# A transformer block with routed experts: the choice of experts spread over four cycles, the rank a chunk later, and the output bias added by TensorE

## The diff under test

- The choice of experts for chunk c - 2 is cut into thirteen parts, done in cycles 4 to 7 of chunk c (it was in cycles 3 and 4).
- The rank and the placing of that choice move to the next chunk: cycle 1 in the first attention (both were in 5), cycles 0 and 1 in the second (they were in 5 and 6). Sends start four (in the second attention three) cycles later. The epilogue gets one more rank, and 26 sends remain for it (22 and 23 before).
- `rows` and `slots` have three buffers (two before).
- One `affine_select` masks both heads of a pair, 512 elements (two of 256 before); PT has 512 columns for a head, of which 384 are used.
- The output bias is no longer added to X by GpSimd: VectorE splits it once into three bf16 parts, and one 128x512 bf16 matmul per chunk adds it in PSUM ahead of the output projection.
- In the first attention the send stands between the two selections of a cycle (it was behind both). In the second the adding of expert rows stands behind the late step (it was ahead of the early one), and the parts of the choice stand ahead of the row maxima.

```diff
-    LAST = [("turn", 1, 0, 7), ("gate_t", 0, -1, 0), ("gate", 0, -1, 1), ("out_t", 0, 0, 2), ("out", 0, 0, 3), ("rank", 0, -1, 4),
+    LAST = [("rank", 0, -2, 4), ("turn", 1, 0, 7), ("gate_t", 0, -1, 0), ("gate", 0, -1, 1), ("out_t", 0, 0, 2), ("out", 0, 0, 3), ("rank", 0, -1, 4),
...
-            self.second.append(Step("query2", g, near, 7) if u % 2 == 0 and near < NCH else Step("rank", 0, c - 2, 7) if u == 5 and c > 1 else None)
+            self.second.append(Step("query2", g, near, 7) if u % 2 == 0 and near < NCH else Step("rank", 0, c - 3, 7) if u == 1 and c > 2 else None)
...
-            self.rank.append(Step("rank", 0, c - 2, 7) if u == 5 and c > 1 else None)
+            self.rank.append(Step("rank", 0, c - 3, 7) if u == 0 and c > 2 else None)
...
-FIRST_SENT = {"a": 2 * UNITS + 6, "b": 2 * UNITS + 7}
+FIRST_SENT = {"a": 3 * UNITS + 2, "b": 3 * UNITS + 2}
+KEPT = 3
+PARTS_A = {4: range(0, 4), 5: range(4, 7), 6: range(7, 9), 7: range(9, 13)}
+PARTS_B = {4: range(0, 3), 5: range(3, 6), 6: range(6, 9), 7: range(9, 13)}
+def parts_at(unit, parts):
+    c, u = divmod(unit, UNITS)
+    return (c - 2, parts[u]) if c > 1 and u in parts else None
+def chosen_of(c):
+    return 13 if c + 2 < NCH else 0
...
-        rows = sb("rows", [P, 2, CT, 2, WIDE])
+        rows = sb("rows", [P, KEPT, CT, 2, WIDE])
...
-                for j in (2 * pair, 2 * pair + 1):
-                    diagonal = PT[:, unit % 2, j, :].rearrange("p (a q) -> p a q", q=P)[:, 0::2, :]
-                    ins = nc.gpsimd.affine_select(out=diagonal, in_=diagonal, pattern=[[0, 2], [1, P]], compare_op=ALU.is_ge, fill=0.0,
-                                                  base=0, channel_multiplier=-1)
-                ins.then_inc(m["masked"], 1)
-            def add_bias(m, w, c, nth):
-                pool.wait_ge(m["ln_ready"], nth)
-                xs = X[:, c * CT:(c + 1) * CT, :]
-                nc.gpsimd.tensor_tensor(xs, xs, w["out_b"][:, :].unsqueeze(1).broadcast_to([P, CT, D]), ALU.add).then_inc(m["biased"], 1)
+                diagonal = PT[:, unit % 2, 2 * pair:2 * pair + 2, :].rearrange("p j (a q) -> p (j a) q", q=2 * P)[:, :, 0:P]
+                nc.gpsimd.affine_select(out=diagonal, in_=diagonal, pattern=[[0, 4], [1, P]], compare_op=ALU.is_ge, fill=0.0,
+                                        base=0, channel_multiplier=-1).then_inc(m["masked"], 1)
...
-                        if c > 1:
-                            pool.wait_ge(kept[n][c % 2], 16 * 2 * CT * (c // 2))
-                        nc.gpsimd.tensor_scalar(rows[:, c % 2, :, :, D:WIDE].rearrange("p t k w -> p (t k) w"), con("ids").unsqueeze(2),
+                        if c >= KEPT:
+                            pool.wait_ge(kept[n][c % KEPT], 16 * 2 * CT * (c // KEPT))
...
                     mask(m, unit, 0)
+                    if sends_at(unit, FIRST_SENT["a"]):
+                        chunk, k = sends_at(unit, FIRST_SENT["a"])
+                        send("a", chunk, range(k, k + 1))
                     if plan.project[unit]:
                         start_rope(plan.project[unit])
                     mask(m, unit, 1)
                     if statistics_a(unit) is not None:
                         root(m, normal_a(unit + 1)[1])
-                    if sends_at(unit, FIRST_SENT["a"]):
-                        chunk, k = sends_at(unit, FIRST_SENT["a"])
-                        send("a", chunk, range(k, k + 1))
-                    if u == 7:
-                        add_bias(m, w, c, norm_b(c))
...
+            def split_bias(m, w):
+                b_ = w["out_b"][:, :]
+                for k in range(3):
+                    own.then(v.tensor_copy(part[k][:, :], b_))
+                    if k < 2:
+                        own.then(v.tensor_tensor(b_, b_, part[k][:, :], ALU.subtract))
+                own.then(v.tensor_scalar(b_, part[0][:, :], ident[:, 0:1], None, ALU.mult))
+                own.then(v.scalar_tensor_tensor(b_, part[1][:, :], ident[:, 1:2], b_, ALU.mult, ALU.add))
+                v.scalar_tensor_tensor(w["out_b_parts"][:, :], part[2][:, :], ident[:, 2:3], b_, ALU.mult, ALU.add).then_inc(m["bias_split"], 1)
...
-                    dve.wait_ge(m["biased"], s.c + 1)
...
-            def choose(values, top, hot):
+            def choose(m, gate_step, parts):
+                c = gate_step.c
+                values = logit[:, c * CT:(c + 1) * CT, :]
                 over_e = lambda ap: ap[:, :].unsqueeze(2).broadcast_to([P, CT, E])
-                own.then(v.tensor_reduce(top[:, :], values, AX, ALU.max))
-                own.then(v.tensor_tensor(work[:, :, :], values, over_e(top), ALU.is_equal))
-                own.then(v.tensor_tensor(work[:, :, :], work[:, :, :], con("prefer").unsqueeze(1).broadcast_to([P, CT, E]), ALU.mult))
-                own.then(v.tensor_reduce(most[:, :], work[:, :, :], AX, ALU.max))
-                own.then(v.tensor_tensor(hot[:, :, :], work[:, :, :], over_e(most), ALU.is_equal))
-            def choose_first(m, s):
-                dve.wait_ge(m["freed_dve"], s.freed)
-                values = logit[:, s.c * CT:(s.c + 1) * CT, :]
-                choose(values, best[0], first_hot)
-                own.then(v.scalar_tensor_tensor(others[:, :, :], first_hot[:, :, :], -3e38, values, ALU.mult, ALU.add))
-            def choose_second(m, c):
-                choose(others[:, :, :], best[1], second_hot)
-                own.did(v.tensor_tensor(gap[:, c * CT:(c + 1) * CT], best[1][:, :], best[0][:, :], ALU.subtract))
-                v.tensor_tensor(chosen_b[:, :, :], first_hot[:, :, :], second_hot[:, :, :], ALU.add).then_inc(m["chosen_ready"], 1)
+                for part_ in parts:
+                    which, k = divmod(part_, 6)
+                    of, top, hot = (values, others[:, :, :])[which % 2], best[which % 2], (first_hot, second_hot)[which % 2]
+                    if part_ == 0:
+                        dve.wait_ge(m["freed_dve"], gate_step.freed)
+                    if part_ == 12:
+                        v.tensor_tensor(chosen_b[:, :, :], first_hot[:, :, :], second_hot[:, :, :], ALU.add).then_inc(m["chosen_ready"], 1)
+                    elif k == 0:
+                        own.then(v.tensor_reduce(top[:, :], of, AX, ALU.max))
+                    elif k == 1:
+                        own.then(v.tensor_tensor(work[:, :, :], of, over_e(top), ALU.is_equal))
+                    elif k == 2:
+                        own.then(v.tensor_tensor(work[:, :, :], work[:, :, :], con("prefer").unsqueeze(1).broadcast_to([P, CT, E]), ALU.mult))
+                    elif k == 3:
+                        own.then(v.tensor_reduce(most[:, :], work[:, :, :], AX, ALU.max))
+                    elif k == 4:
+                        own.then(v.tensor_tensor(hot[:, :, :], work[:, :, :], over_e(most), ALU.is_equal))
+                    elif which == 0:
+                        own.then(v.scalar_tensor_tensor(others[:, :, :], first_hot[:, :, :], -3e38, values, ALU.mult, ALU.add))
+                    else:
+                        own.did(v.tensor_tensor(gap[:, c * CT:(c + 1) * CT], best[1][:, :], best[0][:, :], ALU.subtract))
...
-                        choose_first(m, plan.find("gate", 0, s.c))
-                        choose_second(m, s.c)
+                        choose(m, plan.find("gate", 0, s.c), range(chosen_of(s.c), 13))
...
+                    if plan.second[unit] and plan.second[unit].kind == "rank":
+                        closing(m, w, plan.second[unit], True)
                     if unit + 1 < NCH * UNITS:
                         pair_max(m, unit + 1, 0)
                     if u % 2 == 0 and plan.second[unit]:
                         query_low(unit // 2 + 1)
-                    elif plan.second[unit]:
-                        closing(m, w, plan.second[unit], True)
                     if unit + 1 < NCH * UNITS:
                         pair_max(m, unit + 1, 1)
                     if u % 2 == 0 and plan.second[unit]:
                         key_low(unit // 2 + 1)
                     if plan.close[unit]:
                         closing(m, w, plan.close[unit], True)
-                    if c > 1 and u == 3:
-                        choose_first(m, plan.find("gate", 0, c - 2))
-                    if c > 1 and u == 4:
-                        choose_second(m, c - 2)
-                    if c > 1 and u == 5:
-                        place("a", m, c - 2)
+                    if parts_at(unit, PARTS_A):
+                        chunk, parts = parts_at(unit, PARTS_A)
+                        choose(m, plan.find("gate", 0, chunk), parts)
+                    if u == 1 and c > 2:
+                        place("a", m, c - 3)
+                    if c == 0 and u in (3, 5):
+                        split_bias(att_sems["a" if u == 3 else "b"], layers["a" if u == 3 else "b"])
...
-                    if c and adds_at(unit):
-                        chunk, rows = adds_at(unit)
```

(77 more changed lines are left out.)

## What the kernel has to compute

```python
x = x + attn_a(layernorm(x))   # x: (16, 256, 128) f32; 16 heads of 8, latent 32, rotary
x = x + moe(layernorm(x))
x = x + attn_b(layernorm(x))   # 16 heads of 8, causal
x = x + moe(layernorm(x))      # same expert weights
...
# attention: softmax(causal(q k^T)) v, heads joined, then
return y @ cproj_w.T + cproj_b
# moe: 8 experts, F = 512, two for each token
logits = flat @ gate_w + gate_b
topv, topi = lax.top_k(logits, 2)
topw = softmax(topv)
out_e = gelu(flat @ W1e + b1e) @ W2e + b2e     # weighted by topw, summed
```

## Where the time went without the edit

| | |
|---|---|
| median of 3 executions | 1296.5 us (1281.41 to 1297.41) |
| the profiled execution: its time, its span | 1287.08 us, 1285.3 us |
| busy in the span: PE, PEld | 1080.4 us (84%), 803.1 us (62%) |
| busy: DVE, ACT, POOL | 832.2 us (65%), 657.9 us (51%), 800.6 us (62%) |
| mean granted TensorE clock | 0.895 |
| first and last score matmul of the first attention | 44.6 us, 502.5 us |
| a 128x512 bf16 matmul (L1478), mean | 488 ns |
| add_bias on GpSimd (L614), in the first attention | 1350 ns, one a chunk |

### Profiler output for the unedited kernel

How to read it: one execution, slowest core, us unless ns; L and a number is a source line. 1 busy time by engine, 2 the same in 40 slices (tenths; PEclk the granted TensorE clock), 3 DMA queues, 4 the chain that set the end, 5 groups by cost and what they waited for, 6 DMA issues and landing times.

```text
span 1285.3 us, 31519 instructions
## 1 busy us (share of the span) xinstructions
PE 1080.4 (84%) x11272; PEld 803.1 (62%) x11273; DVE 832.2 (65%) x2174; ACT 657.9 (51%) x1205; POOL 800.6 (62%) x1081
## 2 busy tenths in 40 slices
PE   4699988888888888569999888988999875699991
PEld 3466666666666656349999455655655542499991
DVE  5678878788778765425555567777776654255555
ACT  1276665555555454125555256867677642255550
POOL 1478777787878686525555236768888865255551
PEclk8699988888889887679999979999999987699996
DMA  4420000000000000222222100001000001222226
GB/s 113 128 34 2 2 2 8 10 13 10 10 10 11 10 12 12 61 68 72 70 74 66 53 23 21 14 16 30 21 14 16 14 17 52 71 73 70 72 70 208
DMA packets 68955, 53.06 MB, mean 41 GB/s; under 512 B 20386, under 2 KB 60962, under 8 KB 68834
## 3 DMA queue, kind: packets, MB, share of 16 engines
q1 hardware_dynamic: 56194, 29.77, 8.8%
q0 software_dynamic: 9088, 18.70, 4.3%
q10 hardware_dynamic: 3552, 2.94, 0.9%
HBM read 27.57 MB, written 23.81 MB: 40 GB/s over the span
## 4 chain that ended last, share of the span: by engine, by line
issue 40%; PE 32%; DVE 12%; POOL 5%; DMA 4%; SPq 4%; ACT 2%; DVEq 0%; POOLq 0%; ACTq 0%
PE PS L1810 9%; PE PS L1483 4%; PE PS L1485 3%; PE PS L1484 3%; DMA xg<-expert_in 2%; PE PS L1559 2%; PE PS L1788 2%; DVE M L951 2%; POOL PT L606 2%; PE PS L1541 1%; DVE X L1219 1%; DVE M L950 1%; PE PS L1708 1%; PE PS L1478 1%; POOL expert_in L630 1%
## 5 line engine op out<-in xcount | busy, mean ns | idle before, releaser
L606 POOL TENSOR_SCALAR_AFFINE_SELECT PT<-PT 128x256 f32<-128x256 f32 x512 | 224.4, 462 | 111.2 <-ACT PT L1261 110.3
L1261 ACT ACTIVATE PT<-PS 128x768 f32<-128x768 f32 x256 | 206.9, 808 | 153.0 <-PE PS L1627 91.7
L729 POOL DMA_INDIRECT expert_out<-y_rows,dest x156 | 158.0, 1013 | 163.1 <-DVE y_rows L1174 138.4
L1396 ACT ACTIVATE hid<-PS,b_cols 128x256 f32<-128x256 f32 x312 | 122.5, 475 | 78.2 <-PE PS L1485 71.5
L1810 PE MATMUL PS<-W,hid 128*128 x1248 | 152.2, 275 | 0.1
L630 POOL DMA_INDIRECT expert_in<-rows,slots x128 | 130.5, 1020 | 28.3 <-issue 23.5
L1810 PEld LDWEIGHTS PS<-W,hid 128*128 128x128 f32 x1248 | 146.2, 192 | 0.5 <-issue 0.5
L1559 PE MATMUL PS<-PT,v_aug 128*32 128x256 f32 (+1 forms) x2048 | 117.7, 351 | 4.7 <-POOL PT L606 4.7
L1541 PE MATMUL PS<-causal_b,ident_b 128*128 128x256 bf16 x512 | 105.8, 291 | 18.6 <-DVE q_aug L1052 18.3
L958 DVE TENSOR_REDUCE M<-PS 128x2 f32<-128x256 f32 x128 | 54.1, 423 | 78.6 <-PE PS L1616 78.3
L653 POOL TENSOR_TENSOR straight<-whole,C 128x512 f32<-128x512 f32 x64 | 82.3, 1286 | 28.9 <-ACT whole L1280 28.6
(11 more groups left out here) (261 smaller groups left out, 3221.2 us busy)
## 6 DMA issues: line engine op xcount, KB each, us to landing
xg<-expert_in SPq DMA_DIRECT2D x78, 129.0 KB
got<-expert_out SPq DMA_DIRECT2D x32, 128.0 KB, 2.2
W<-expert_out SPq DMA_DIRECT2D x8, 512.0 KB, 6.9
expert_out<-y_rows,dest POOLq DMA_INDIRECT x156
W<-in_L_ffn_w_dram SPq DMA_DIRECT2D x1, 2048.0 KB, 10.9
expert_in<-rows,slots POOLq DMA_INDIRECT x128
expert_in<-C SPq DMA_DIRECT2D x16, 128.0 KB
out_dram<-X SPq DMA_DIRECT2D x8, 256.0 KB, 3.5
```

What stands on the lines that cost most here:

```text
L606: ins = nc.gpsimd.affine_select(out=diagonal, in_=diagonal, pattern=[[0, 2], [1, P]], compare_op=ALU.is_ge, fill=0.0, base=0, channel_mult ...
L729: nc.gpsimd.indirect_dma_start(out=expert_out, out_offset=bass.IndirectOffsetOnAxis(ap=dest[:, i % 4, b_:b_ + 1], axis=0), in_=y_rows[:, i ...
L1261: s.activation(PT[:, unit % 2, 2 * pair:2 * pair + 2, :], PS[:, 4:6, 0:3 * P], ACT.Exp).then_inc(m["exp_done"], 1)
L1396: ins = s.activation(hid[:, r % 2, k, :], h_bank[r % 2][k // 2][:, k % 2 * ROWS:(k % 2 + 1) * ROWS], ACT.Gelu, bias=b1_cols[:, bass.ds(e * ...
```

## On the chip

The kernel now needs 1.2% less time.

The changed kernel took 1279.03 us (median of 10 runs, 1263.47 to 1281.09) against 1291.87 us before (10 runs, 1281.41 to 1298.57): a ratio of 0.9875 with a 95% interval of 0.9823 to 0.9927, so 1.2% faster (the two medians alone give 0.990). Of the 24 executions of the kernel before that were timed beside the experiments, the eight slow ones (1299.0 to 1311.2 us, at a mean granted clock of 0.881 to 0.895) are left out of their ratios. The profiled execution took 1276.87 us, its span is 1275.1 us, the mean granted clock 0.905 (0.895 before).

A forecast was written before the change was run, and what follows sets the result against it. In the two attentions no engine is full and TensorE is held up in order. Terms 22 + 6 + 3 + 5 - 8 = 28 us off 1296.5 gave about 1268 us, range 1248 to 1289 us in 8 cases of 10.

The forecast's parts named there:

- this step: Attention cycles: with the rank a chunk later, part of TensorE's idle time before it is gained, 22 us.
- The clock: TensorE in the attentions: steadier work keeps its granted clock up, 5 us gained.
- Selection and bias: GpSimd in the attentions: joined selections gain 6 us, bias off GpSimd 3 us; bias matmuls cost 4 us on the path.
- The step that failed: Epilogues of both attentions: four and three more sends at 1051 ns each, costing another 4 us.
- The way to the other side: Choice ahead of row maxima, send ahead of second selection: 0.3 us over a hundred cycles, about 1325 us; slower by over 2%: 0.07.

## Looking back

### Why the prediction was nearly right, and what it missed

It forecast 1268 us from 1296.5, 28 us or 2.2% off, within 1248 to 1289 us. Measured were medians of 1279 us from 1291.9 us, 12.8 us off; the ratio of 0.9875 (0.9823 to 0.9927) says 1.2%. That is inside the range and on the forecast side, with about half of the gain, and within the 2% to which the prediction gave 0.41, against 0.52 for more. Between the two profiled executions the difference is 10.2 us: 35.4 us gained in the cycles of the two attentions, 21.7 us given back between each attention and its experts, 3.5 us lost elsewhere.

**The main cause of the gain: the rank and what follows it no longer stand right behind the choice of experts.** With only choice, rank, buffers and the moved steps changed, the first attention's cycles fell from 453.1 to 430.3 us and the second's from 319.3 to 312.7 us, 29.4 us together. With the choice put back into two lumps but the rank left late, they took 430.7 us and 305.2 us, as in the full change. So the distance between the choice and its user pays, and cutting the choice into thirteen parts does not. The later rank was never run by itself: placing and sends that start later, and a third row buffer, are in all of these kernels. That the rank's place is what counts in the first attention rests on its wait, 12.5 us before and 2.6 us after, and on the six falls of the clock beside it.

**The prediction gave this step 22 us, and got there by a wrong count.** It put TensorE's idle time before the sixteen ranks at 67.4 us, 50 us of it in the cycles. These 67.4 us count the wait of the matmul and of its weight load, the same time twice. The matmuls waited 32.3 us in all: 17.3 us in the epilogues, 12.5 us in the first attention's cycles, 2.5 us in the second's. More than 15 us could not be gained from this wait in the cycles, and 10 us of it went. That the term still came near the measured 29.4 us was luck: the rest came mostly through the clock in the first attention, and in the second through a shorter wait of TensorE for VectorE's queries (18.3 us before, 11.7 us in the full change), where the rank's wait stayed (2.5 and 2.4 us). Which of the moved steps shortened it is open.

**The clock was under-sized.** Forecast: 5 us. From 186 to 502 us the granted clock was 0.87 before, and 0.92 in the corresponding 293 us after. At levels of 1 and 0.5 this is (1 - 0.87) x 2 x 316 = 82 us at the lower level against 47 us, and at half speed each costs at most half: up to 18 us of the 23 us that this stretch became shorter, an estimate. TensorE's busy time there fell from 275.9 to 260.0 us for nearly the same matmuls (3614 and 3582), its idle time only from 40.1 to 33.0 us. The rank's wait was dear less by its length than because the clock fell to 0.5 beside it, six times in this stretch. Five further falls stood at a wait of 2.5 to 3.4 us for the keys, and in the changed kernel that wait is 1.4 us at most; of its six falls three still come beside a rank. So not every fall that went was the rank's. The section "HAM oscillation — how this bites in real kernels" of the Trainium skill's page "TensorE: Matmul & The Clock Gate" tells the same of waits for DMA, and counts half of the slow time as lost; the trace agrees in kind, here with waits of 1.2 and 2.3 us one after the other.

**Selection and bias: neither the sum nor the mechanism.** Forecast: 9 us gained less 4 us for the bias matmuls. The size of a joined selection was right (812 ns against 2 x 511 ns in the first attention). On top of the new choice the two parts gained 9.7 us (medians of 1291.32 and 1281.59 us, 0.7%), nothing of it in the first attention's cycles. With these two parts alone on the old kernel the time rose to 1306.75 us (ratio 1.0118, 1.0059 to 1.0177): the second attention's cycles took 336.7 us at a granted clock of 0.86 (319.3 us at 0.95 before). So the two halves of the change do not add. Why the clock was lower in the one order than in the other was not found, and the kernel before itself had executions as long at as low a clock.

**The step that failed: the epilogues.** The prediction charged 4 us for the four and three more sends that the two epilogues get, at 1051 ns each. The ways that hold them grew by 21.7 us: the way from the last scores to the first expert product rose from 62.4 to 73.4 us and from 69.0 to 79.7 us. The count of sends was right; their place was not looked at. Because the rank of chunk 5 moved into the epilogue, its eight sends fell behind the last layer norm's root, for which GpSimd waited 11.3 and 9.3 us (6.7 and 5.8 us before), and 24 sends then ran in a row (eighteen stood behind that wait before), the last one 15.5 us after chunk 7's targets (10.5 us before). SyncE's sixteen small fills of the experts' lists, which the first tile waits for, took 25.1 us beside them in place of 15.6 us. From chunk 7's targets to the first read of a tile it took 31.3 and 31.6 us, where it had taken 20.3 and 19.6 us; that is the whole loss. With these eight sends put ahead of the root, and the extra rank kept, the ways were 65.7 and 69.0 us and the time 1261.03 us: ratio 0.9746 (0.9679 to 0.9813), where the changed kernel had 0.9929 (0.9887 to 0.997) on the same chip.

**The way to the other side** (each of two moved steps might delay its cycle by 0.3 us) had two parts. The choice ahead of the row maxima in the second attention was not tested alone; the cycles there became 13.7 us shorter all the same. The send between the two selections of the first attention did cost time: with it behind both again, the cycles took 423.1 us in place of 430 to 431 us. That is 7.3 us over the 38 cycles that hold a send, 0.19 us each where 0.3 us was feared. The prediction named this cost but left it out of its sum.

### What to carry to other kernels

Put some cycles between a chain of small operations and the in-order engine that needs its end; how the chain was cut made no difference here. Before you price a wait, see whether the view lists it for the matmul and again for its weight load, and how much of it lies where the change does not reach. When a step moves a cycle or a chunk later in a loop, redo the order of the epilogue too: what slips out of the last turn lands behind waits that it has nothing to do with. And time the parts of a change together as well as alone: here they did not add.

### What the runs showed of the hardware

- Short waits close together came before falls of TensorE's clock: waits of 1.2 and 2.3 us between 304 and 308.7 us, TensorE busy 1.17 us of these 4.7 us, then 0.5 granted from 308.8 us to shortly before 316 us. The longest wait that stood at a fall in the cycles from 186 to 502 us was 3.4 us.
- `affine_select` on GpSimd in the second attention: 414 ns for 256 elements a partition, 642 ns for 512. An estimate from the two: 186 ns fixed and 0.89 ns an element.
- Beside the 24 sends in a row, small work issued or done by other engines took longer (first epilogue). VectorE's expert tables (from the last targets to `row_of`) took 14.5 us, 4.6 us before and 5.5 us with eight sends taken out of the row; the sixteen fills that SyncE issues took 25.1, 15.6 and 19.0 us, from the first issue to the last. What they share with the sends was not tested.
